# Second layer of a four-layer attention and expert network: routing steps at other ticks, and the second group's expert results added inside the next attention

**Profile.** How to read it: one execution, slowest core, us unless ns; L and a number is a source line. 1 busy time by engine, 2 the same in 40 slices (tenths; PEclk the granted TensorE clock), 3 DMA queues, 4 the chain that set the end, 5 groups by cost and what they waited for, 6 DMA issues and landing times. The chain is left out here.

```text
span 1791.5 us, 45428 instructions
## 1 busy us (share of the span) xinstructions
PE 1538.1 (86%) x14497; PEld 1229.0 (69%) x14497; DVE 1255.8 (70%) x3555; ACT 1040.9 (58%) x3509; POOL 850.1 (47%) x1454
## 2 busy tenths in 40 slices
PE   3884659999999997886599998899959999978999
PEld 1663438888888885776366665688946666547888
DVE  5787775766666864426489987866738888867555
ACT  2443125777777675444488886444438888853443
POOL 2676443443434454544477774333356666522220
PEclk8555559999999999889599999999969999999999
DMA  6441119993000001222200000000000000000000
GB/s 230 107 113 46 51 41 132 130 127 40 2 2 2 2 12 57 82 81 64 79 12 9 9 10 4 1 1 1 1 18 18 19 20 20 9 3 4 14 13 20
DMA packets 144796, 71.89 MB, mean 40 GB/s; under 512 B 62577, under 2 KB 135169, under 8 KB 144225
## 3 DMA queue, kind: packets, MB, share of 16 engines
q1 hardware_dynamic: 142112, 64.38, 18.6%
q0 software_dynamic: 2496, 5.13, 0.8%
HBM read 43.30 MB, written 26.18 MB: 39 GB/s over the span
## 5 line engine op out<-in xcount | busy, mean ns | idle before, releaser
L1684 ACT ACTIVATE a_prob<-psum,a_neg_max 128x128 f32<-128x128 f32 x1024 | 281.9, 422 | 35.2 <-DVE a_neg_max L1466 35.2
L1288 ACT ACTIVATE a_prob<-psum,a_neg_max 128x128 f32<-128x128 f32 x512 | 180.8, 379 | 122.8 <-DVE a_neg_max L1147 122.7
L1466 DVE TENSOR_REDUCE a_neg_max<-psum 128x4 f32<-128x512 f32 x256 | 164.2, 684 | 62.4 <-PE psum L1589 62.4
L1599 PE MATMUL psum<-ident,a_prob 128*128 128x128 f32 x1024 | 164.3, 284 | 29.4 <-DVE a_probT L1473 23.7
L1241 POOL TENSOR_TENSOR a_prob<-a_prob,a_rden 128x512 f32<-128x512 f32 x128 | 131.1, 1036 | 90.0 <-DVE a_rden L1188 89.9
L1599 PEld LDWEIGHTS psum<-ident,a_prob 128*128 128x128 f32 x1024 | 113.2, 143 | 67.4 <-ACT a_prob L1684 47.9
L2298 DVE TENSOR_TENSOR mlp_wact<-mlp_act,mlp_choice 128x512 f32<-128x512 f32 x128 | 88.5, 692 | 93.6 <-PE psum L2100 93.2
L2138 ACT ACTIVATE mlp_sil<-psum 128x512 f32<-128x512 f32 x128 | 76.5, 598 | 119.0 <-DVE mlp_act L2291 87.8
L195 POOL TENSOR_TENSOR a_ln_rstd<-a_ln_var,minus_half 128x1 f32<-128x1 f32 x96 | 54.1, 564 | 191.3 <-DVE a_ln_var L190 191.3
L2111 PE MATMUL psum<-g_down,mlp_wactT 128*128 128x128 f32 x1024 | 136.5, 277 | 0.9
L1147 DVE TENSOR_REDUCE a_neg_max<-psum 128x4 f32<-128x512 f32 x128 | 82.4, 685 | 77.2 <-PE psum L1063 75.9
(11 more groups left out here) (403 smaller groups left out, 4481.4 us busy)
## 6 DMA issues: line engine op xcount, KB each, us to landing
expert_rows<-a_zeros SPq DMA_DIRECT2D x16, 1088.0 KB, 15.3
m_mb<-running_max_rows SPq DMA_DIRECT2D x32, 256.0 KB, 3.4
f_w<-in_experts SPq DMA_DIRECT2D x64, 64.0 KB, 1.8
a_cv<-in_ctxT SPq DMA_DIRECT2D x64, 64.0 KB, 1.8
mlp_x_slot<-expert_rows SPq DMA_DIRECT2D x46, 64.5 KB, 1.8
mlp_w<-in_f_w1b SPq DMA_DIRECT2D x8, 258.0 KB, 3.9
X<-in_x SPq DMA_DIRECT2D x4, 512.0 KB, 5.4
ctxT<-in_ctxT SPq DMA_DIRECT2D x1, 2048.0 KB, 12.4
```

Source lines behind the costliest of these rows:

```text
L1288: ins = nc.scalar.activation(prob[:, h, odd, i * P:(i + 1) * P], R.bank[2 + odd][:, i * P:(i + 1) * P], ACT.Exp, bias=neg_max[:, odd, i:i ...
L1466: V.tensor_reduce(neg_max[:, q, :], sc, AX.X, ALU.max, negate=True).then_inc(s["maxed"], 1)
L1599: mm = T.transpose(R.bank[TURN_BANK][:, i * P:(i + 1) * P], prob[:, d, q, i * P:(i + 1) * P], R.ident[:, :])
L1684: ins = nc.scalar.activation(prob[:, d, q, i * P:(i + 1) * P], R.bank[2 + q][:, i * P:(i + 1) * P], ACT.Exp, bias=neg_max[:, q, i:i + 1])
```

**Timings so far.**

- time, median of 3 runs: 1790.04 us (1786.9 to 1790.54)
- the profiled execution, its own time: 1793.24 us
- its span in the profile: 1791.5 us
- busy over the span: PE 86%, DVE 70%, ACT 58%, POOL 47%
- 16x64-head attention, 480 to 520 us: busy in 40 us: PE 40.00, DVE 25.44, ACT 29.59, POOL 18.25
- 840 to 880 us: busy in 40 us: PE 11.99, DVE 17.07, ACT 9.75, POOL 14.17; granted clock 0.53
- 16x8-head attention, 960 to 1000 us: busy in 40 us: PE 37.70, DVE 36.43, ACT 34.10, POOL 30.04

**Computes.**

```python
# layer 1 (the second): attention, then one expert of 8 for each token
x = x + gate * attention_16x64(layernorm(x), ctx)          # gate = tanh(...)
h = layernorm(x)
logits = (h @ wg_red.T) @ normalised(wg).T                 # 8 logits a token
score, e = max(softmax(logits)), argmax(logits)
x = x + score * (gelu(h @ w1[e] + b1[e]) @ w2[e] + b2[e])
# layer 2 (the third): attention with 16 heads of 8
h = layernorm(x)
q, k, v = h @ Wq + bq, ctx @ Wk + bk, ctx @ Wv + bv
x = x + concat_heads(softmax(q k^T / sqrt(8)) v) @ Wo + bo
```

**Modification.** In the 16x64-head attention the routing steps of the first group stand at other ticks: the logits of its second half at ticks 16 and 17 in place of 18 and 19, then one DVE step in each tick from 18 to 27, where two stood in each tick from 20 to 24. At the end of the expert part the second group's return is taken out. The 16x8-head attention now loads those rows, and in its ticks 0 to 16 does for one batch a tick what stood alone before: scale, add and statistics on DVE (`add_back`), the root on POOL (`root_back`), the normalising on DVE (`normalise_back`), the transpose on PE (`turn_back`) and the store on ACT (`store_back`). `back` is the same helper with which the attention norms its own results for the next part. All of that attention's ticks are now written out (`HEAD = B`), without the hardware loop.

```diff
@@ -250,7 +250,7 @@
...
         self.lg, self.gate, self.best = m.sb("lg", N, E), m.sb("gate", N, E), m.sb("best", N)
-        self.score = m.sb("score", B)
+        self.score = R.score
         self.const = m.sb("const", 40 + 3 * ALL)
@@ -1018,7 +1018,7 @@
...
-                    if u in (1, 2, 10, 11, 18, 19, 21):
+                    if u in (1, 2, 10, 11, 16, 17, 20):
                         pe.wait_ge(s["res_link"], 2 * u + 1)
@@ -1029,12 +1029,11 @@
...
                         route.turn_logits(pe, 0, 0, region)
-                    if u == 18:
-                        pe.wait_ge(norm.stored, Sorted.N)
+                    if u == 16:
                         route.products(pe, 0, 1, region)
-                    if u == 19:
+                    if u == 17:
                         route.turn_logits(pe, 0, 1, region)
-                    if u == 21:
+                    if u == 20:
                         route.count_tokens(pe, 0, region)
@@ -1043,11 +1042,11 @@
...
                         pe.wait_ge(route.s["wr_ready"], 1)
-                    if u in (10, 18):
+                    if u in (10, 16):
                         pe.wait_ge(route.s["copied"], 1 if u == 10 else 2)
-                    if u in (11, 19):
+                    if u in (11, 17):
                         pe.wait_ge(route.s["shifted"], 1 if u == 11 else 2)
-                    if u == 21:
+                    if u == 20:
                         pe.wait_ge(route.s["ranked"], 1)
@@ -1196,29 +1195,29 @@
...
                         route.copy_combined(dve, region)
-                    if u in (10, 18) and h == 0:
-                        route.copy_logits(dve, 0, int(u == 18), region)
-                    if u in (11, 19) and h == 0:
-                        route.best_logits(dve, 0, int(u == 19), region)
+                    if u in (10, 16) and h == 0:
+                        route.copy_logits(dve, 0, int(u == 16), region)
+                    if u in (11, 17) and h == 0:
+                        route.best_logits(dve, 0, int(u == 17), region)
+                    if u == 18 and h == 0:
+                        route.scores(dve, 0)
+                    if u == 19 and h == 0:
+                        route.choose(dve, 0)
                     if u == 20 and h == 0:
-                        route.scores(dve, 0)
-                    if u == 20 and h == 1:
-                        route.choose(dve, 0)
+                        route.copy_counts(dve, 0, region)
                     if u == 21 and h == 0:
-                        route.copy_counts(dve, 0, region)
-                    if u == 21 and h == 1:
                         route.totals(dve, 0)
...
                         route.shift_ranks(dve, 0)
-                    if u == 22 and h == 1:
+                    if u == 23 and h == 0:
                         route.places(dve, 0)
-                    if u == 23 and h == 0:
+                    if u == 24 and h == 0:
                         route.count_tiles(dve, 0)
-                    if u == 23 and h == 1:
+                    if u == 25 and h == 0:
                         route.find_experts(dve, 0)
-                    if u == 24 and h == 0:
+                    if u == 26 and h == 0:
                         route.find_rows(dve, 0)
-                    if u == 24 and h == 1:
+                    if u == 27 and h == 0:
                         route.finish_tables(dve, 0)
@@ -1325,8 +1324,7 @@
...
     OWN = 40
-    HEAD = None if kind == 2 else B
+    HEAD = B
     TURN_BANK, VALUE_BANK = 6, 7
@@ -1335,6 +1333,17 @@
...
         cv = m.sb("cv", 2, P)
+        if kind == 2:
+            N, PB = Sorted.N, 4
+            second = Resident()
+            second.X, second.XNT, second.ident = R.X[:, N:B, :], R.XNT[:, N:B, :], R.ident
+            second.minus_half, second.carrier = R.minus_half, R.carrier
+            y_back = R.w["l1"]["kv"][:, :].rearrange("p (b d) -> p b d", b=N)
+            back = NextNorm(nc, Memory(nc, ctx, "a2_back"), second, R.bank[0][:, 384:512])
+            s_added = m.sem("added")
+            s_back = [m.sem(f"back{i}") for i in range(N // PB)]
+            by_token = R.expert_out[0:B * P, :].rearrange("(p b) d -> p b d", b=B)
@@ -1383,6 +1392,12 @@
...
                 if kind == 2:
+                    for sem, count in R.last_sent:
+                        sp.wait_ge(sem, count)
+                    for q in range(N // PB):
+                        sp.dma_start(y_back[:, q * PB:(q + 1) * PB, :], by_token[:, N + q * PB:N + (q + 1) * PB, :]) \
+                            .then_inc(s_back[q], 16)
                     for dst, src, sem in R.late:
@@ -1437,12 +1452,18 @@
...
+                    if kind == 2 and u >= N:
+                        pool.wait_ge(back.xn_ready, u - N + 1)
                     T2(row(R.X, u), row(R.X, u), W["bo"][:, :], ALU.add).then_inc(s["biased"], 1)
+                def root_back(u, d, g):
+                    if u < N:
+                        back.root(pool, u, d)
...
                 if kind == 2:
-                    run_ticks(pool, B, 1, [root, (split_qk, 0), (add_bias, S)])
+                    run_ticks(pool, B, 1, [root, (root_back, 0), (split_qk, 0), (add_bias, S)], head=B)
                 else:
@@ -1529,9 +1550,25 @@
...
                 if kind == 2:
+                    def add_back(u, d, g):
+                        if u >= N:
+                            return
+                        if u % PB == 0:
+                            dve.wait_ge(s_back[u // PB], 16)
+                        V.scalar_tensor_tensor(out=second.X[:, u, :], in0=y_back[:, u, :],
+                                               scalar=R.score[:, N + u:N + u + 1], in1=second.X[:, u, :],
+                                               op0=ALU.mult, op1=ALU.add).then_inc(s_added, 1)
+                        dve.wait_ge(s_added, u + 1)
+                        back.statistics(dve, u, d)
+                    def normalise_back(u, d, g):
+                        if u < N:
+                            back.normalise(dve, u, d)
                     run_ticks(dve, B, 1, [
                         (row_max(0, 1), S), (copy_prob(1), S + 1), (row_max(2, 3), S), (evac_v, S + 1),
-                        (residual, S + 4), (normalise, NT - 1), (copy_prob(3), S + 1), (normalise_heads, S + 2)])
+                        (residual, S + 4), (normalise, NT - 1), (copy_prob(3), S + 1), (normalise_heads, S + 2),
+                        (normalise_back, 1), (add_back, 0)], head=B)
                 else:
@@ -1543,7 +1580,13 @@
...
+                def turn_back(u, d, g):
+                    if u < N:
+                        wait(pe, s["qe"], u + 2)
+                        back.transpose(pe, u, d)
                 def project_q_k(u, d, g):
+                    wait(pe, back.stored, min(u - 1, N))
                     wait(pe, s["qe"], u)
@@ -1609,6 +1652,8 @@
...
                             wait(pe, s["o"], u)
+                        if part == 2 and u == 0:
+                            pe.wait_ge(s["ones"], 2)
                         what = part // 2
@@ -1638,13 +1683,12 @@
...
                     R.arrived(pe, f"l{kind}_{name}")
-                pe.wait_ge(s["ones"], 2)
                 if kind == 3:
...
                     (scores, S), (values(0), S + 2), (turn_prob(1), S + 1),
-                    (turn_norm, NT), (values(1), S + 2), (turn_prob(2), S + 1), (values(2), S + 2)] +
+                    (turn_norm, NT)] + ([(turn_back, 2)] if kind == 2 else []) + [(values(1), S + 2), (turn_prob(2), S + 1), (values(2), S + 2)] +
                     front + [(turn_prob(3), S + 1), (values(3), S + 2), (project_out, S + 3), (project_v, S),
@@ -1703,10 +1747,21 @@
...
+                def store_both(u, d, g):
+                    k = u + NT - 2
+                    if 0 <= k < N:
+                        act.wait_ge(back.transposed, k + 1)
+                    store(u, d, g)
+                def store_back(u, d, g):
+                    if u < N:
+                        back.store(act, u, d)
                 if kind == 2:
                     run_ticks(act, B, 1, [
-                        (exp(0, 1), S), (store, NT), (copy_prob(2), S + 1), (exp(2, 3), S),
-                        (copy_prob(0), S), (evac_q_k, Q)])
+                        (exp(0, 1), S), (store_both, NT), (store_back, 2), (copy_prob(2), S + 1), (exp(2, 3), S),
+                        (copy_prob(0), S), (evac_q_k, Q)], head=B)
                 else:
@@ -1765,14 +1820,15 @@
...
+        R.last_sent = [(s_y[n % Y_SLOTS], 16 * (n // Y_SLOTS + 1)) for n in range(ALL - Y_SLOTS, ALL)]
         with nc.Block() as block:
...
                         scattered(sp, n)
-                    if g:
-                        sp.wait_ge(s_tail, PARTS * g)
                     for q in range(PARTS):
@@ -1796,8 +1852,6 @@
...
                         bring_back(0)
-                bring_back(1)
             @block.gpsimd
@@ -1822,7 +1876,7 @@
...
```

(28 more changed lines are left out.)

**Outcome.** About level: a run takes 0.48% more time than it did.

The kernel took 1801.29 us (median, 1796.71 to 1805.39) against 1789.52 us before (1786.9 to 1794.68): a ratio of 1.0048, 95% interval 1.003 to 1.0066, so slower by about half a per cent; the two medians alone are 11.8 us (0.66%) apart, and the ratio, 8.6 us, is the smaller. The profiled execution's span is 1798.8 us against 1791.5, 7.3 us more.

A forecast was written before the change was run, and what follows sets the result against it. The prediction took a chain of single engines to bound the kernel at the seam between expert part and 16x8-head attention. Its terms, -20 + 2 + 15 - 4 = -7 us, gave 1783 us, between 1774 and 1793.

The forecast's parts named there:

- the routing steps: 16x64-head attention, PE busy 35.34 of 40 us with doubled steps: one step a tick was to give 4 us back.
- the seam: Between expert part and 16x8-head attention: without the second group's return the attention was to begin about 20 us sooner.
- the start of the attention: 16x8-head attention: waiting for returned rows on DVE and the root ahead of the first split were to cost 2 us.
- the price inside the attention: 16x8-head attention: moved work on DVE was to add about 15 us, ten or eleven ticks growing 1.1 to 1.4 us.
- The first six ticks: 16x8-head attention: DVE's idle time there was to hide most of the moved work, about 0.4 us each in four.
- Without the hardware loop: 16x8-head attention with all ticks written out: perhaps nothing was to change.
- The rival named in the prediction: 16x8-head attention: POOL's q and k split, behind the root, lengthens sixteen ticks 2 us each: 1800 us; slower given 0.15.

**Why the prediction was wrong.**

The forecast was 1783 us, faster, in a range of 1774 to 1793; the kernel takes 1801.29 us. Of four terms three came out near their sizes, one of them partly by luck, and one, the routing steps, had the wrong sign.

**What failed: the routing steps.** The prediction read that TensorE was busy 35.34 of 40 us where routing steps stood two to a tick, put this down to their being two, and expected 4 us back with one a tick. The trace shows 9.84 us lost between the residual additions of batch 16 and 31, and with only the routing steps moved the kernel took 1804.84 us against 1792.31 (a ratio of 1.0083), while with only the second group's return moved into the attention it took 1794.28 (1.0005). So the moved routing steps are the cause of the slower time.

The mechanism is seen in one tick, which has two halves with a list of stages each. In the first half DVE also has the residual, the statistics and the norm of a batch, and the routing step comes last; the next thing on its list is the copy of the values out of PSUM, for which TensorE's next projection waits. The kernel after, DVE and PE in that half and the row maximum of the next:

```profile
611.70 0.98 DVE L204 TENSOR_SCALAR route_rows<-X,a_ln_mean_var,a_ln_rstd 128x128 f32<-128x128 f32 x1 [0.55 <-POOL a_ln_rstd L195]
612.60 1.02 DVE L405 SCALAR_TENSOR_TENSOR route_shift<-route_const,route_first 128x8 f32<-128x8 f32 x1
613.65 0.29 DVE L408 TENSOR_TENSOR route_rank<-route_rank,route_run 128x128 f32<-128x128 f32 x1
613.98 0.29 DVE L409 TENSOR_TENSOR route_rank<-route_rank,route_shift 128x128 f32<-128x128 f32 x1
614.30 0.69 DVE L1137 COPY l_kv<-psum 128x512 f32<-128x512 f32 x1
...
615.14 0.36 PE L1079 MATMUL psum<-a_ct_high,k_high 128*128 128x256 f32 x1 [1.58 <-DVE l_kv L1137]
...
621.80 1.29 DVE L1146 TENSOR_REDUCE a_neg_max<-psum 128x4 f32<-128x512 f32 x2 [2.89 <-PE psum L1062]
```

The step delays the copy, and TensorE stands 1.58 us. In the second half DVE idles 2.89 us before the row maximum. The kernel before put its second step of a tick just there, and it cost nothing:

```profile
614.48 0.73 DVE L413 TENSOR_TENSOR route_rank<-route_rank,route_mask 128x128 f32<-128x128 f32 x1
615.24 0.38 DVE L414 TENSOR_REDUCE route_place<-route_rank 128x16 f32<-128x128 f32 x1
615.65 0.48 DVE L415 CAST route_place_i<-route_place 128x16 int32<-128x16 f32 x1
...
617.47 0.69 DVE L1147 TENSOR_REDUCE a_neg_max<-psum 128x4 f32<-128x512 f32 x1 [1.33 <-PE psum L1063]
```

1.33 us of idle time were left after it. So the ticks with two steps, one in each half, took 13.64 to 14.67 us against 12.93 without a step, and a tick with only the first of the two takes the same: 14.08 for `scores` (14.06 with `choose` behind it before), 13.60 for the copy of the counts (13.64), 14.67 for `shift_ranks` (14.67). The change did not halve a load; it took five free steps out of the idle half and gave each the full half of a tick, about 1.7 us apiece. TensorE's waits for that copy went from four (5.8 us) to eight (12.3 us). With nine of the steps put into the second half the kernel took 1787.61 us against 1792.31, those waits were gone, and the stretch between the two residual additions took 174.98 us, 5.9 us less than before. So the gain that the prediction looked for was there, but it came from the half of the tick and not from the number of steps in it. The trace before held this: four of its five two-step ticks show one wait of TensorE each, for the copy behind the first step, and the prediction did not ask in which half.

One period grew to 16.51 us, 1.8 us beyond the 14.67 us of the others, where TensorE's granted clock fell after the wait (in the last section). Of the 9.84 us lost some 8 are then the new ticks' own; with only the return moved, and so the routing steps at their ticks of before, one period had such a fall too.

**What held: the seam.** The forecast of 20 us for taking the second group's return out of the seam between the expert part and the 16x8-head attention came to 18.74 us in the trace; the step from the last store to the attention's first instruction grew from 3.54 to 4.80 us. It was 3.54 us in both kernels whose attention has the hardware loop and 4.80 to 5.11 us in the three with all ticks written out; whether that is the cause was not tested.

**What held: the start of the attention.** 2 us were forecast, for waiting on the returned rows and on GpSimd's root ahead of the first split, and 2.16 us are measured from the attention's first instruction to the first scores. In the kernel after, that root waits 3.84 us for DVE's statistics of the first returned batch.

**What held in its sum: the price inside the attention.** About 15 us were forecast for the sixteen score periods, and 15.59 us are measured. As forecast, DVE's idle 0.51 us ahead of the row maximum is used up and the rest lengthens the tick: from batch 7 to 15 a period is 8.12 to 8.16 us against 7.1 to 7.2, 1.0 us more where 1.1 to 1.4 were forecast. That the sum fits is partly luck. The first six ticks were to hide most of the work, some 0.4 us each in four of them, but their periods grew by 6.7 us together, 2.8 of it in the first, where TensorE waited for the store of the first returned batch:

```profile
868.74 0.80 PE L1592 MATMUL psum<-XNT,l_q 128*128 128x128 f32 x2 [2.74 <-ACT XNT L220]
```

The nine periods behind them grew by 9.0 us. The idle 1.70 us of an early tick, on which the hiding rested, was that of one tick: the first row maximum of the next, at 895.77 us of the trace before, has 0.50.

Without the hardware loop the ticks that follow take 7.10 us against 7.12, next to nothing, as said.

**The rival named in the prediction did not come.** It had the split of q and k on GpSimd, now behind a root that waits for DVE's last step, lengthen each of the sixteen ticks by 2 us. In the kernel after GpSimd waits for the input of that root and still has time to spare; its row in such a tick:

```profile
947.91 0.55 POOL L195 TENSOR_TENSOR a_back_ln_rstd<-a_back_ln_var,minus_half 128x1 f32<-128x1 f32 x1 [2.28 <-DVE a_back_ln_var L190]
```

It idled 2.28 us before. The split's last product of the tick ahead was done at 944.71 us, 1.39 us before the scores that read it began, and DVE, with no idle time before its row maximum, is what the tick waits for.

**What the prediction did not have.** The expert part between the two attentions was 2.81 us shorter in the trace after than before, though nothing of it changed but its end; it was shorter by 1.2 to 3.3 us in the other three kernels' traces too. That includes the kernel with only the routing steps moved, whose expert part is that of before, so the moved return does not explain it; the cause stays open. With the terms as measured, -18.7 + 2.2 + 15.6 + 9.8 = +8.9 us, and the ratio of 1.0048 is 8.6 us.

**What to carry to other kernels.**

A step of side work costs by the slot that it stands in, not by how many share a tick: look, for each half of a tick, at the idle time of its engine and at what the next instruction on its list releases. An even spread of steps is worse than two together if it moves them from an idle slot to one whose next item the bounding engine waits for. When work moves from a seam into a saturated pipeline, price it by the saturated engine's idle time per tick, and price the first ticks, where the pipeline fills, by themselves; here the 18.7 us won at the seam and the 17.8 us paid behind it nearly cancel.

**What the runs showed of the hardware.**

DVE's small instructions took far longer while GpSimd's multiplication ran: `route_shift`, 128x8, took 1.02 us in the first half of a tick, beside GpSimd's two multiplications of 611.55 to 613.59 us, and 0.14 us in the second half just before the next one began at 602.31 us; there the following addition, 128x128, took 1.18 us beside it and 0.29 us as a rule. The Trainium skill, "SBUF — State Buffer", section "Who interferes with whom", says that a DVE instruction with two SBUF inputs contends with a GpSimd instruction that reads SBUF, and that whichever starts first blocks the other; the trace agrees for GpSimd as the first: `route_shift`, begun at 612.60 us, ended at 613.62, as GpSimd's second multiplication did (613.59), and took 1.02 against 0.14 us.

A wait of under 2 us was followed by a lower clock. In the kernel after, four windows around the tick of 16.51 us (PE, PEld, DVE, ACT, POOL, clock, DMA):

```profile
640.00:656.00 16.00, 14.39 (x133) 12.20 (x132) 11.20 (x29) 10.81 (x44) 7.70 (x9) 1.00 0.03 10
656.00:660.00 4.00, 2.14 (x23) 1.76 (x23) 3.90 (x7) 0.92 (x3) 3.75 (x5) 1.00 0.00 0
660.00:663.00 3.00, 3.00 (x17) 2.98 (x16) 1.92 (x5) 3.00 (x18) 0.96 (x2) 0.52 0.12 30
663.00:676.00 13.00, 11.43 (x112) 9.54 (x111) 7.66 (x21) 6.58 (x23) 6.25 (x7) 0.98 0.03 9
```

TensorE was busy 2.14 of 4 us at the full clock, and in the next 3 us the granted clock was 0.52, near the lower level of 1.2 GHz. The wait had lasted 1.86 us; the seven other waits for the copy in this trace, 0.98 to 1.67 us, brought no such fall. With the routing steps alone one period of 16.34 us has one as well, after a wait of 1.68 us, with a granted clock of 0.50 from 604 to 606 us, while a wait of 1.85 us in the same trace brought none (a clock of 1.00 from 660 to 668 us): the length of the wait alone does not decide it. With the return alone one period of 16.22 us has a fall, after a wait of 1.62 us, with 0.66 from 640 to 644 us; the same tick of the kernel before, after a wait of 1.62 us too, kept a clock of 1.00 and took 14.66 us; with the steps in the second half, TensorE was busy throughout 600 to 640 us and the clock stayed at 1.00.
